# Attention with a MoE tail: q and k stacked as two heads to 128 rows, scores as two 64-row matmuls

## The edit

The stacks move to tiles of their own (`q_stack`, `k_stack`). For a pair of heads q is stacked as head 0 high, rest, head 1 high, rest, which is one transpose for two heads; k is stacked twice, once with the high part in both places of a head and once with the rest in both. This makes 8 transposes for q and 16 for k in a tile, where there were 16 and 16, and three banks where there were four. The rows 0 to 63 of the transposed stacks belong to the pair's first head and the rows 64 to 127 to its second. A score is now the sum of two matmuls over 64 rows, q with k's high part and q with k's rest, and the two heads' matmuls alternate. ScalarE copies the q bank and k's rest, VectorE k's high part. The high part and the rest of q are written once, not twice. TensorE's loop over the middle pairs is unrolled. The raw weights, which lay in qT's space, lie in kT's.

```diff
-        qT = sb("qT", [P, HEADS, T], F16)
-        kT = sb("kT", [P, HEADS, T], F16)
+        qT = sb("qT", [P, PAIRS, T], F16)
+        kT = sb("kT", [P, 2 * PAIRS, T], F16)
+        q_stack = sb("q_stack", [P, 2, PAIRS, P], F16)
+        k_stack = sb("k_stack", [P, 2, 2 * PAIRS, P], F16)
...
+        def part_of(w, t, lo):
+
+            if w == 0:
+                return q_stack[:, t % 2].rearrange("p j (s f d) -> p (j s) f d", s=2, f=2)[:, :, lo, :]
+            return k_stack[:, t % 2, lo * PAIRS:(lo + 1) * PAIRS].rearrange("p j (s f d) -> p (j s) f d", s=2, f=2)
...
+        def source(t, w):
+
+            return normed(t)[:, w] if w == 0 else twice(t, w)
...
-        windows = [[("h", w + 1, 0)] * (w + 1 < TB) + [(k, w - 2, f) for f in range(2) for k in "qk"] * (w >= 2)
+        windows = [[("h", w + 1, 0)] * (w + 1 < TB) + [("q", w - 2, 0), ("k", w - 2, 0), ("k", w - 2, 1)] * (w >= 2)
...
-                    for i in range(HALF):
-                        parts = stack("qk".index(kind), t)[:, f * HALF + i].rearrange("p f d -> p (f d)")
+                    for i in range(PAIRS):
+                        parts = q_stack[:, t % 2, i] if kind == "q" else k_stack[:, t % 2, f * PAIRS + i]
                         last = pe.transpose(bank.bitcast(F16)[:, i * P:(i + 1) * P], parts, id16[:])
...
                 def scores(j, c, odd):
 
                     pe.wait_ge(exp_ready, (b * PAIRS + j) * CH + c + 1)
-                    for s in range(2):
-                        hd = 2 * j + s
-                        for at, kb, qb, n in chunks[c]:
-                            last = pe.matmul(scores_ps(c, odd, s)[:, at:at + n * P],
-                                             kT[:, bass.ds(hd, 1), kb * P:(kb + 1) * P].rearrange("p a b -> p (a b)"),
-                                             qT[:, bass.ds(hd, 1), qb * P:(qb + n) * P].rearrange("p a b -> p (a b)"),
-                                             start=True, stop=True)
+                    for at, kb, qb, n in chunks[c]:
+                        for lo in range(2):
+                            for s in range(2):
+                                rows = slice(s * ODD, (s + 1) * ODD)
+                                last = pe.matmul(scores_ps(c, odd, s)[:, at:at + n * P],
+                                                 kT[rows, bass.ds(j + lo * PAIRS, 1), kb * P:(kb + 1) * P].rearrange("p a b -> p (a b)"),
+                                                 qT[rows, bass.ds(j, 1), qb * P:(qb + n) * P].rearrange("p a b -> p (a b)"),
+                                                 start=lo == 0, stop=lo == 1, skip_group_check=True)
                     last.then_inc(sc_ready, 1)
...
-                with pe.Fori(1, PAIRS // 2 - 1) as m:
+                for m in range(1, PAIRS // 2 - 1):
                     two_pairs(m)
...
-                        copy_q(done, 0)
+                        copy_q(done)
...
-                            act.copy(places(k, t, 0), twice(t, k)).then_inc(parts_ready, 1)
+                            act.copy(part_of(k, t, 0), source(t, k)).then_inc(parts_ready, 1)
...
-                        copy_q(done, 1)
+                        copy_k_lo(done)
...
-                        dve.tensor_tensor(places(w, t, 1), twice(t, w), hi, ALU.subtract).then_inc(stack_ready, 1)
+                        dve.tensor_tensor(part_of(w, t, 1), source(t, w), hi_of(t, w), ALU.subtract).then_inc(stack_ready, 1)
...
-                        copy_k(done, 0)
+                        copy_k_hi(done)
...
-                    if done >= 0:
-                        copy_k(done, 1)
```

More of the change, by code:

```diff
@@ L120, in attention_programs @@
     PAIRS = HEADS // 2
-    HALF = HEADS // 2
     chunks = score_chunks(TB)
@@ L176, in attention_programs @@
         assert GT == TB // 2
-        wraw = qT[:].rearrange("p a b -> p (a b)").bitcast(F32)[:, 0:3 * KC * C].rearrange(
+        wraw = kT[:].rearrange("p a b -> p (a b)").bitcast(F32)[:, 0:3 * KC * C].rearrange(
             "p (w o c) -> p w o c", w=3, o=KC)
@@ L190, in twice, with hi_of @@
             return normed(t)[:, w].unsqueeze(2).broadcast_to([P, HEADS, 2, DH])
[L192 to L199, removed]
+        def part_of(w, t, lo):
+            if w == 0:
+                return q_stack[:, t % 2].rearrange("p j (s f d) -> p (j s) f d", s=2, f=2)[:, :, lo, :]
+            return k_stack[:, t % 2, lo * PAIRS:(lo + 1) * PAIRS].rearrange("p j (s f d) -> p (j s) f d", s=2, f=2)
+        def hi_of(t, w):
+            hi = part_of(w, t, 0)
+            return hi if w == 0 else hi[:, :, 0, :].unsqueeze(2).broadcast_to([P, HEADS, 2, DH])
+        def source(t, w):
+            return normed(t)[:, w] if w == 0 else twice(t, w)
         def place_of(c):
@@ L225, in attention_programs @@
         assert len(turns) % 2 == 0
-        OWN = {("h", 0, 0): 0, ("q", TB - 1, 0): 0, ("k", TB - 1, 0): 1, ("q", TB - 1, 1): 2}
+        OWN = {("h", 0, 0): 0, ("q", TB - 1, 0): 0, ("k", TB - 1, 0): 1, ("k", TB - 1, 1): 2}
         def bank_of(use):
@@ L254, in attention_programs @@
         nqk_ready, parts_ready, stack_ready = sem("nqk_ready"), sem("parts_ready"), sem("stack_ready")
-        qT_psum, kT_psum, qT_done, kT_done = sem("qT_psum"), sem("kT_psum"), sem("qT_done"), sem("kT_done")
+        qT_psum, kT_psum, qT_done, kT_done = sem("qT_psum"), two("kT_psum"), sem("qT_done"), two("kT_done")
         sc_ready, exp_ready, p_ready, p_used = sem("sc_ready"), sem("exp_ready"), sem("p_ready"), sem("p_used")
@@ L355, in tensor @@
             pe.sem_inc(qkv_ready, 2)
-            pe.sem_inc(kT_psum, 4)
+            for f in range(2):
+                pe.sem_inc(kT_psum[f], 2)
             pe.sem_inc(p_used, RING + 1)
@@ L390, in wait_read @@
                     else:
-                        pe.wait_ge(qT_done if kind == "q" else kT_done, 2 * (b * TB + t) + f + 1)
+                        pe.wait_ge(qT_done if kind == "q" else kT_done[f], b * TB + t + 1)
                 def transposes(use):
@@ L408, in transposes @@
                     pe.wait_ge(stack_ready, 2 * (b * TB + t) + "qk".index(kind) + 1)
-                    for i in range(HALF):
-                        parts = stack("qk".index(kind), t)[:, f * HALF + i].rearrange("p f d -> p (f d)")
+                    for i in range(PAIRS):
+                        parts = q_stack[:, t % 2, i] if kind == "q" else k_stack[:, t % 2, f * PAIRS + i]
                         last = pe.transpose(bank.bitcast(F16)[:, i * P:(i + 1) * P], parts, id16[:])
-                    last.then_inc(qT_psum if kind == "q" else kT_psum, 1)
+                    last.then_inc(qT_psum if kind == "q" else kT_psum[f], 1)
                 def window(w):
@@ L439, in batch @@
                     window(w)
-                pe.wait_ge(qT_done, 2 * TB * (b + 1))
-                pe.wait_ge(kT_done, 2 * TB * (b + 1))
+                for done in (qT_done, *kT_done):
+                    pe.wait_ge(done, TB * (b + 1))
                 def scores(j, c, odd):
                     pe.wait_ge(exp_ready, (b * PAIRS + j) * CH + c + 1)
-                    for s in range(2):
-                        hd = 2 * j + s
-                        for at, kb, qb, n in chunks[c]:
-                            last = pe.matmul(scores_ps(c, odd, s)[:, at:at + n * P],
-                                             kT[:, bass.ds(hd, 1), kb * P:(kb + 1) * P].rearrange("p a b -> p (a b)"),
-                                             qT[:, bass.ds(hd, 1), qb * P:(qb + n) * P].rearrange("p a b -> p (a b)"),
-                                             start=True, stop=True)
+                    for at, kb, qb, n in chunks[c]:
[6 more added lines that the diff above has]
+                                                 start=lo == 0, stop=lo == 1, skip_group_check=True)
                     last.then_inc(sc_ready, 1)
@@ L547, in batch, with copy_q, copy_k_lo @@
             def batch(b, first, last):
[L548 to L551, removed]
+                def copy_q(t):
+                    act.wait_ge(qT_psum, b * TB + t + 1)
+                    act.copy(qT[:, :, t * P:(t + 1) * P],
+                             ps[:, bank_of(("q", t, 0)), :].bitcast(F16).rearrange("p (h c) -> p h c", h=PAIRS)
                              ).then_inc(qT_done, 1)
+                def copy_k_lo(t):
+                    act.wait_ge(kT_psum[1], 2 + b * TB + t + 1)
+                    act.copy(kT[:, PAIRS:, t * P:(t + 1) * P],
+                             ps[:, bank_of(("k", t, 1)), :].bitcast(F16).rearrange("p (h c) -> p h c", h=PAIRS)
+                             ).then_inc(kT_done[1], 1)
                 for w in range(TB + 2):
@@ L574, in batch @@
                     if done >= 0:
-                        copy_q(done, 0)
+                        copy_q(done)
                     if 0 <= t < TB:
-                        act.wait_ge(kT_psum, 2 * (b * TB + t) + 2)
+                        act.wait_ge(kT_psum[1], b * TB + t + 1)
```

(10 more changed lines are left out.)

## The program it belongs to

```python
q = (x @ wq.T).reshape(B, T, H, D).transpose(0, 2, 1, 3)      # B, T, C = 4, 1024, 512; H = 16, D = 32
k = (x @ wk.T).reshape(B, T, H, D).transpose(0, 2, 1, 3)
v = (x @ wv.T).reshape(B, T, H, D).transpose(0, 2, 1, 3)
q, k, v = (_l2norm(q), _l2norm(k), _l2norm(v))
scores = jnp.einsum('bhqd,bhkd->bhqk', q, k) * tau[0]
scores = jnp.where(causal, scores, -jnp.inf)
p = jax.nn.softmax(scores, axis=-1)
out = jnp.einsum('bhqk,bhkd->bhqd', p, v)
```

## Baseline

| | us |
|---|---|
| median of 3 runs | 1746.43 |
| lowest and highest | 1745.33, 1748.11 |
| the profiled execution's own time | 1747.33 |
| its span | 1745.6 |
| PE busy | 1620.5 (93%) |
| PE weight loads (PEld) | 1100.8 (63%) |
| VectorE (DVE) busy | 908.3 (52%) |
| ScalarE (ACT) busy | 823.3 (47%) |
| score matmuls, L449, 768 of them | 158.9 |
| products with v, L474, 1536 records | 287.1 |
| exponentials, L544, 288 of them | 331.0 |

### One profiled run, no edit

The page is one execution under the profiler, slowest core; times in us unless marked ns, Lnnn a source line. Parts: engine busy times, 40 slices in busy tenths (PEclk is TensorE's granted clock), DMA queues, the critical chain, the costliest instruction groups (busy, mean ns, idle before and its releaser), DMA issues.

```text
span 1745.6 us, 25522 instructions
## 1 busy us (share of the span) xinstructions
PE 1620.5 (93%) x8992; PEld 1100.8 (63%) x8992; DVE 908.3 (52%) x2086; ACT 823.3 (47%) x986; POOL 535.8 (31%) x573
## 2 busy tenths in 40 slices
PE   7989999899997999988987999999999999999986
PEld 5743357433574335753336777778888888888875
DVE  7866359763497534973547557572212212212356
ACT  3567745677355774557754333332222222222353
POOL 1004410144101431014335344554444444433100
PEclk9989999899998999989999999999999999999998
DMA  9210000400004000041016444534887897886697
GB/s 360 81 43 1 1 1 15 83 1 1 2 2 96 1 0 1 1 97 49 24 48 152 155 160 161 174 135 142 253 226 203 226 253 202 218 251 145 172 233 182
DMA packets 89072, 198.63 MB, mean 114 GB/s; under 512 B 13071, under 2 KB 13199, under 8 KB 87040
## 3 DMA queue, kind: packets, MB, share of 16 engines
q1 hardware_dynamic: 61440, 135.52, 22.7%
q0 software_dynamic: 27520, 61.61, 17.4%
HBM read 130.25 MB, written 77.79 MB: 119 GB/s over the span
## 4 chain that ended last, share of the span: by engine, by line
PE 62%; DVE 20%; issue 7%; ACT 6%; DMA 3%; POOL 1%; DVEq 0%; ACTq 0%; SPq 0%; POOLq 0%
PE ps_att L474 14%; PE ps_ffn L69 7%; PE ps_att L449 7%; PE ps_ffn L71 7%; PE ps_ffn L70 7%; PE ps_ffn L1416 7%; PE ps_ffn L1427 3%; DVE ss L765 3%; PE ps_att L489 2%; ACT probs L544 2%; PE ps_ffn L1406 2%; PE ps_att L69 1%; DVE kT L817 1%; PE ps_att L71 1%; PE ps_att L70 1%
## 5 line engine op out<-in xcount | busy, mean ns | idle before, releaser
L544 ACT ACTIVATE probs<-ps_att,tau_sb 128x1024 f32<-128x1024 f32 x288 | 331.0, 1201 | 119.9 <-PE ps_att L449 119.6
L350 POOL TENSOR_TENSOR probs<-probs,tri 128x256 f32<-128x256 f32 x256 | 189.3, 762 | 394.7 <-ACT probs L544 394.6
L474 PE MATMUL ps_att<-probs,v_now 128*33 128x512 f32 (+3 forms) x1536 | 287.1, 501 | 8.7 <-POOL probs L350 8.1
L867 DVE COPY sums<-ps_att 33x512 f32<-33x512 f32 x128 | 88.0, 687 | 207.2 <-PE ps_att L474 205.2
L69 PE MATMUL ps_ffn<-hT_now,weights 128*128 128x512 f32 x384 | 173.9, 453 | 15.3 <-DVE prod_sh L1614 10.2
L474 PEld LDWEIGHTS ps_att<-probs,v_now 128*33 128x33 f32 x1536 | 75.9, 112 | 169.7 <-issue 108.6
L449 PE MATMUL ps_att<-qT,kT 128*128 (+4 forms) x768 | 158.9, 338 | 23.2 <-ACT probs L544 15.7
L1244 POOL DMA_INDIRECT tok<-pair,cell x128 | 134.2, 1049 | 128.3 <-DVE cell L1671 91.7
L69 PE MATMUL ps_att<-weights,hT_hi 128*128 128x512 f32 x384 | 163.2, 425 | 6.4 <-DVE hT_lo L746 2.7
L1288 POOL DMA_INDIRECT acc<-y,tok_tab x64 | 101.3, 1583 | 202.0 <-DMA acc<-y,tok_tab 146.5
L449 PEld LDWEIGHTS ps_att<-qT,kT 128*128 128x128 f16 (+1 forms) x768 | 63.4, 99 | 144.3 <-issue 91.5
(11 more groups left out here) (198 smaller groups left out, 2868.9 us busy)
## 6 DMA issues: line engine op xcount, KB each, us to landing
w_gu<-in_L_ffn_Wg SPq DMA_DIRECT2D x64, 256.0 KB, 3.0
w_gu<-in_L_ffn_Wu SPq DMA_DIRECT2D x64, 256.0 KB, 3.6
w_d<-in_L_ffn_Wd SPq DMA_DIRECT2D x64, 256.0 KB, 4.4
hT<-hT_route SPq DMA_DIRECT2D x7, 2048.0 KB, 7.1
hT_now<-hT POOLq DMA_DIRECT2D x7, 2048.0 KB, 8.4
out<-att POOLq DMA_DIRECT2D x16, 512.0 KB, 6.4
h<-h_sh SPq DMA_DIRECT2D x8, 1024.0 KB, 5.3
acc<-acc SPq DMA_DIRECT2D x8, 1024.0 KB, 8.5
```

The lines of the kernel that those rows point to most:

```text
L350: last = pool.tensor_tensor(block_at, block_at, tri[:].unsqueeze(1).broadcast_to([P, 2, P]), ALU.mult)
L474: last = pe.matmul(ps[s * ODD:s * ODD + VW, BANK_SUM + f, col:col + n * P], v_now[:, slot, s, kb, :], probs_of(c, s)[:, at:at + n * P], st ...
L544: act.activation(probs[:, place_of(c), :], ps[:, at:at + 2, :].rearrange("p a b -> p (a b)"), ACT.Exp, bias=tau_sb[:, 2:3], scale=tau_sb[: ...
L867: dve.tensor_copy(sums[rows, f * BANK:(f + 1) * BANK], ps[rows, BANK_SUM + f, :]).then_inc(sums_done, 1)
```

## A guess before measuring

TensorE was taken to bound the score stage, with VectorE as full as TensorE in the projection stage. Sum: 1746.4 - 24 (projection stage and batch ends) + 5 (scores) = 1727 us, between 1708 and 1790 us in 8 of 10 cases.

## Measured

Faster: a run takes 1.4% less time than it did.

The changed kernel takes 1722.23 us (median of 4 runs, 1721.10 to 1725.82) against 1745.88 us before; the ratio is 0.9863 with a 95% interval of 0.9839 to 0.9886, so it is 23.7 us faster. The forecast of 1727 us lay 4.8 us above that.

A forecast was written before the change was run, and what follows sets the result against it.

The forecast's parts named there:

- Scores: Score stage: doubled 64-row matmuls in opposite row halves stream at the same time, so PE's column time stays; about +5 us.
- The hint: Products with the probabilities: two heads write different partition halves, and eight records of 610 ns are through in 1.91 us.
- the 5 us allowed: Score stage: 0.04 us per two chunks, 144 times, for twice the weight loads and the short runs; about +5 us.
- The price of no overlap: Score stage, strongest counter-case: each 0.96 us doubles, 144 times, +138 us, kernel near 1860 us; chance of slower 0.27.
- Transposes: Projection stage: a group of eight transposes holds TensorE's stream 0.43 us; one goes for each of 32 tiles, 14 us.
- VectorE, as full as TensorE: Projection stage: VectorE loses a 0.68 us copy and about half a 1.23 us subtraction per tile, so TensorE's gain comes through.
- some 10 us more at the batches' ends: Each batch's end: shorter chains give some 10 us more, making about -24 us in all with TensorE's gain.
- The unrolled loop: TensorE's loop over the middle pairs: unrolling put at nothing, since TensorE shows no gap in the loop.

## Looking back

### Why the prediction was right

The kernel became 23.7 us faster (1745.88 to 1722.23 us) because the projection stage became shorter, by 17.1 us over its four bodies (tile 1 to 8) and 7.4 us over its four tails (from the eighth tile to the first exponential), while the doubled score matmuls nearly kept their time. The cause in that stage is that in each of 32 tiles TensorE lost a group of eight transposes (a tile went from 10.91 to 10.39 us) and VectorE 1.22 us of work; with all of the old projection work put back into the changed kernel and the score matmuls left in pairs, the gain was gone (1753.1 us).

*Scores: two heads' 64-row matmuls in opposite row halves stream at the same time, so that the score stage costs about 5 us.* Right, on a weak hint. The hint was that eight records of the products with v, 610 ns each (the mean of those of 512 columns; over all widths it is 501 ns), are through in 1.91 us. But the four 128-row score matmuls of before, which have no partner, overlap in their records too (397 ns each, four in 0.96 us), so overlapping records do not show it; a run does. Eight 64-row matmuls of two heads hold TensorE's stream 0.97 us, where four over 128 rows held it 0.96. With both heads put in the same half, everything else alike, the eight took 1.83 us and the kernel 1832.4 us (one run), 110 us more: the overlap is the condition of the whole change. The score stages add up to 463.2 us for 463.0; at equal granted clock they are a little longer (113.7 us for 113.1 at 0.97, 112.5 for 111.6 at 0.98), an estimate of about 3 us over four batches, for the 5 us allowed. That the two sums are equal in the traces is owed in part to the granted clock, which in the changed kernel's trace was higher in the third and fourth batch (0.98 and 0.98, for 0.96 and 0.95) and lower in the second (0.96 for 0.98). The Trainium skill, "TensorE: Matmul & The Clock Gate", section "Part 3: Packing small matmuls — row/col tiling", says that matmuls in different row groups run at once in the array, with a speed-up of 3.07 from four row tiles. The trace agrees, with 1.83 / 0.97 = 1.9 from two. Its section "Why this matters for your kernels" says that a single matmul over 32 rows takes as long as one over 128. The run with both heads in one half agrees for 64 rows (1.83 us for eight, 0.96 us for four over 128 rows).

*The price of no overlap: 138 us.* Too high. It doubled the whole 0.96 us of a group of two chunks; the group rose by 0.86 us (124 us for 144 groups), and 17 us of that fell into time in which TensorE had been idle anyhow. Measured 110 us.

*Transposes: one group of eight less per tile saves TensorE 14 us, since TensorE bounds the tiles.* Right, as to the mechanism and nearly in size. With the group alone put back the kernel took 1739.8 us, and the bodies and tails of its trace were 13.0 us longer than those of the change; a tile went from 10.39 to 10.91 us in every batch. That is 0.52 us, not the 0.43 us read from one group before: the matmul behind a group of transposes also holds the stream longer, 0.31 us (303.28 to 303.59 us in the trace of before) where others hold it 0.23.

*VectorE, as full as TensorE, loses work too (a copy and half a subtraction a tile), so that TensorE's gain comes through, with some 10 us more at the batches' ends.* The sum was right, the place half, so that the agreement of the sums (24 us forecast, 24.5 us in bodies and tails) is partly luck; the 10 us had no working behind it. The tails gave 7.4 us. Of the bodies' 17.1 us, the group of transposes alone took back 12.2; the other 4.9 us came nearly all from the second to the fourth batch, where VectorE also does the norm of the batch before and two tiles of each batch had waited for it (11.5 for 10.9 us; the 1.7 us that TensorE waited in the second batch's body before are all put down to VectorE). VectorE's weight was understated: it was a second limit within the tiles, not only at their end. With one copy and one subtraction of 0.68 us a tile put back, and no transposes, the kernel took 1745.7 us, all of the gain gone, although 4 to 10 us had been expected; with the subtraction alone it took 1729.5 us. The two limits are not a sum: the group of transposes alone cost 17.6 us and VectorE's work alone 23.4, together 41, but with all of the old projection work back the kernel was only 30.9 us slower than the change. In a tile mostly the longer of the two streams counts: three tiles in a row of the second batch took 10.91, 10.90 and 10.91 us with the transposes back, 10.69, 12.01 and 10.38 us with VectorE's work back, and 10.90, 12.07 and 10.90 us with everything back; two others took up to 0.5 us more than with either. So each piece put back hides some of the saving of the other. ScalarE's shorter cast of q, which stands in the chain of the tails too, was not put back alone; what it gave is open.

*The unrolled loop is worth nothing.* Right within what can be told: the loop unrolled in the kernel before gave a ratio of 0.9985 (0.9964 to 1.0005), and at the same granted clock a score stage was as long (111.60 for 111.61 us).

### What to carry to other kernels

A matmul over 64 rows held TensorE's stream as long as one over 128, so halving the rows and doubling the matmuls is nearly free only if each has a partner in the other row half next to it in the stream. Then the layout that it allows can be chosen for what it saves elsewhere. Where two engines are both over 90% busy in a stage, take work from both in one change: with the transposes gone but VectorE's work kept (two instructions of 0.68 us a tile, not in their old places) the kernel was no faster than before (1745.7 us), with VectorE's work gone but the transposes in place it was 6 us faster, and with both gone 23.7 us. And look at what an instruction holds up, not only at its length: the copy that stood ahead of the one that frees a buffer for the other engine cost more than a subtraction of the same length.

### What the runs showed that was not expected

Short runs of columns cost little in the paired form: a group of 16 matmuls (each chunk in two runs of columns) held TensorE's stream no longer than one of 8, 0.97 us until the products with v start. The timeline of PE of the changed kernel:

```profile
369.11 1.04 PE L458 MATMUL ps_att<-qT,kT 64*128 64x384 f16 x12
...
371.93 1.05 PE L458 MATMUL ps_att<-qT,kT 64*128 64x384 f16 x16
372.90 1.92 PE L483 MATMUL ps_att<-probs,v_now 128*33 128x384 f32 x12
```

That is 0.97 us for 16 weight loads and 16 matmuls, 61 ns for a load and a matmul together. The second surprise is how unevenly two VectorE instructions of 0.68 us weigh: the subtraction alone cost 7.3 us of the kernel's time, and the copy on top of it 16 us more, where each is 22 us long in 32 tiles. No run had the copy alone or in another place, so how much of the 16 us is its place is open.
